# Product-key stage: gathered tiles at other slots, and the first gathered unit's lookups ahead of the dense ones

**Profiler page.** The page is one execution under the profiler, slowest core; times in us unless marked ns, Lnnn a source line. Parts: engine busy times, 40 slices in busy tenths (PEclk is TensorE's granted clock), DMA queues, the critical chain, the costliest instruction groups (busy, mean ns, idle before and its releaser), DMA issues. The chain is left out here.

```text
span 4561.5 us, 49587 instructions
## 1 busy us (share of the span) xinstructions
PE 3538.7 (78%) x13764; PEld 2091.5 (46%) x13871; DVE 3253.7 (71%) x7629; ACT 1868.2 (41%) x4058; POOL 1885.8 (41%) x1391
## 2 busy tenths in 40 slices
PE   4555777765899888899988888996538888888676
PEld 2223332333344434454443433554427776666664
DVE  5986788875999888234988842228988888888255
ACT  3765655631345444333554442321014444443311
POOL 0000688851477777242777773000013333333200
PEclk7775888875999999999999998995855555555555
DMA  0003000001122222110222220000000000000000
GB/s 23 0 1 75 1 1 1 1 6 45 53 71 73 70 74 70 26 32 23 72 72 75 71 77 26 0 1 25 0 14 0 0 0 0 0 0 0 4 7 10
DMA packets 68808, 125.68 MB, mean 28 GB/s; under 512 B 31156, under 2 KB 32886, under 8 KB 66936
## 3 DMA queue, kind: packets, MB, share of 16 engines
q0 software_dynamic: 32768, 67.17, 5.8%
q1 hardware_dynamic: 35832, 56.18, 4.3%
HBM read 122.75 MB, written 0.52 MB: 27 GB/s over the span
## 5 line engine op out<-in xcount | busy, mean ns | idle before, releaser
L2505 POOL DMA_INDIRECT pkm_got<-in_pk_rows,pkm_rows x1024 | 1090.5, 1065 | 620.0 <-issue 310.0
L2039 POOL TENSOR_TENSOR gat_e<-gat_e,gat_cnt 128x2048 f32<-128x2048 f32 x64 | 351.5, 5492 | 1151.8 <-DVE gat_e L2063 1151.8
L2590 PE MATMUL pkm_ps_l<-pkm_simT,pkm_pick 128*128 128x512 f32 x1024 | 563.7, 633 | 56.7 <-ACT pkm_e_now L2799 55.5
L2566 PE MATMUL pkm_ps_kv<-pkm_w_now,pkm_table 128*128 128x512 f32 x1024 | 535.5, 605 | 5.7 <-DVE pkm_w_now L3129 1.2
L1986 PE MATMUL gat_ps_a<-graph_feat,gat_turned 128*128 128x5 f32 x2048 | 431.0, 339 | 133.3 <-ACT gat_turned L2023 133.3
L2799 ACT ACTIVATE pkm_e_now<-pkm_ps_l 128x512 f32<-128x512 f32 x512 | 304.2, 594 | 528.7 <-PE pkm_ps_l L2590 483.8
L1986 PEld LDWEIGHTS gat_ps_a<-graph_feat,gat_turned 128*128 128x128 f32 x2048 | 431.5, 315 | 161.2 <-ACT gat_turned L2023 160.4
L3129 DVE SCALAR_TENSOR_TENSOR pkm_w_now<-pkm_ps_m,pkm_e_now 128x512 f32<-128x512 f32 x512 | 349.6, 683 | 216.8 <-ACT pkm_e_now L2799 135.2
L1084 PE MATMUL treeo_ps<-tree_w,treeo_x_now 128*128 128x512 bf16 x1504 | 368.6, 406 | 130.3 <-DVE treeo_handed L1147 116.6
L2780 ACT ACTIVATE pkm_got<-pkm_got,pkm_weight 128x128 f32<-128x128 f32 x1024 | 325.7, 393 | 175.4 <-DMA pkm_got<-in_pk_rows,pkm_rows 175.1
L1104 ACT ACTIVATE treeo_by_act<-treeo_ps,tree_gates 128x64 f32<-128x64 f32 x1280 | 279.6, 332 | 207.5 <-PE treeo_ps L1084 176.8
(11 more groups left out here) (658 smaller groups left out, 6701.7 us busy)
## 6 DMA issues: line engine op xcount, KB each, us to landing
pkm_table<-in_pk_table SPq DMA_DIRECT2D x128, 256.0 KB, 2.8
pkm_got<-in_pk_rows,pkm_rows POOLq DMA_INDIRECT x1024
gate_raw<-in_tree_w SPq DMA_DIRECT2D x16, 512.0 KB, 8.6
pkm_pick<-in_pk_pick SPq DMA_DIRECT2D x1, 2048.0 KB
conv_ids<-in_ids SPq DMA_DIRECT2D x2, 512.0 KB, 6.5
emb_pos<-in_positions SPq DMA_DIRECT2D x1, 1024.0 KB
keys_src<-in_edges SPq DMA_DIRECT2D x1, 1024.0 KB
keys_dst<-in_edges SPq DMA_DIRECT2D x1, 1024.0 KB
```

Of the source, the lines that this page charges most:

```text
L2039: g.tensor_tensor(e1[:, hd, :], e2[:, hd % 2, :], cnt[:, r, :], ALU.mult).then_inc(weighted, 1)
L2505: g.indirect_dma_start(got[:, q % GOT_RING, k, :], None, d["pk_rows"], bass.IndirectOffsetOnAxis(ap=rows[:, r, i, k:k + 1].bitcast(U32), a ...
L2566: pe.matmul(ps_kv[:, seg % 2, :], table[:, n // PIECE % RING, n % PIECE, :], w_now[:, n % 2, :], start=(c == 0), stop=(c == CHUNKS - 1)).t ...
L2590: pe.matmul(ps_l[:, n % 2, :], pick[:, c, :], simT[:, u % 2, hh, :], start=True, stop=True).then_inc(l_made, 1)
```

**Starting point.**

- time, median of 3 runs: 4561.88 us (4561.78 to 4562.86)
- the profiled execution: time / span: 4563.27 us / 4561.5 us
- busy PE / DVE / ACT / POOL (whole kernel): 78% / 71% / 41% / 41%
- indirect gathers (L2505): x1024, mean 1065 ns, 1090.5 us busy
- slot multiply on VectorE (L3129): x512, mean 683 ns
- slot matmuls (L2590, L2566): x1024 each, 633 and 605 ns

**Computes.**

```python
q = (x @ Wq_pk).reshape(b, n, P, HEADS, DIM_KEY).transpose(2, 0, 1, 3, 4)
sim = jnp.einsum('pbnhd,pkhd->pbnhk', q, pk_keys)
scores, idx = jax.lax.top_k(sim, PK_TOPK)                    # 16 of 64, twice
index = idx[0][..., :, None] + (idx[1] * NUM_KEYS)[..., None, :]
score = scores[0][..., :, None] + scores[1][..., None, :]
final_scores, pk_idx = jax.lax.top_k(score, FINAL_TOPK)      # 16 of 256
final_indices = jnp.take_along_axis(index, pk_idx, axis=-1)
final_scores = jax.nn.softmax(final_scores, axis=-1)
...
k = jnp.einsum('bnhk,bnhkd->bnhd', final_scores, keys_table[ind])
v = jnp.einsum('bnhk,bnhkd->bnhd', final_scores, values_table[ind])
out = causal_attention((x @ Wq) * DIM ** (-0.5), k, v)
return out @ Wo
```

**Change tried.** The steps of gathered unit 0 are run before those of dense unit 0, ahead of slot 0, and the similarities of unit 1 are made there too; unit 0 has 109 steps between its slots where it had 169. The dense slots take up 26 tiles (first batch) and 27 (second) in place of 27 and 31, from slot 4 on, every 8 slots with five and four places left out. The attention takes the other 6 and 5, from its slot 1 on every 8 slots, where it took 5 and 1 from slot 8 on every 12. The wait before a turned tile in the attention is for another count to suit. What is computed is the same.

```diff
-        lead = GATHER_QUANTA if self.first else 0
+        lead = 0
...
-        if self.first:
-            self.queries.update({1: (0, 1), 14: (1, 1)})
...
-EVENT_START = (28, 4)
-EVENT_EVERY = 8
-EVENTS_A = (27, 31)
 EVENTS = 32
-EVENT_B_START, EVENT_B_EVERY = 8, NP
+EVENT_LAGS = 10
+GAPS = ((2, 8, 14, 20, 26), (9, 15, 21, 27))
+
+
+def event_slots(b):
+
+    first = (4, 4)[b]
+    return [at for j, at in enumerate(range(first, SLOTS_B - EVENT_LAGS, 8)) if j not in GAPS[b]]
+
+
+EVENT_SLOTS = [event_slots(b) for b in range(B)]
+EVENTS_A = [len(at) for at in EVENT_SLOTS]
+EVENT_B_START, EVENT_B_EVERY = 1, 8
...
 def due(n, lag):
 
-    b = n // SLOTS_B
-    at = n % SLOTS_B - EVENT_START[b] - lag
-    if at < 0 or at % EVENT_EVERY or at // EVENT_EVERY >= EVENTS_A[b]:
-        return None
-    return b * EVENTS + at // EVENT_EVERY
+    b, at = n // SLOTS_B, n % SLOTS_B - lag
+    return b * EVENTS + EVENT_SLOTS[b].index(at) if at in EVENT_SLOTS[b] else None
...
                         if due_b(b, slot, 9) is not None:
-                            pe.wait_ge(y_kept, 2 * e)
+                            pe.wait_ge(y_kept, 2 * e - (k < 3) + (k >= 8))
                             turn_gathered(due_b(b, slot, 9))
...
             for hh in range(2):
                 turn_similarities(0, hh)
+            for kind in range(2):
+                for part in range(3):
+                    query(kind, 1, part)
...
             exp_gaps(0)
+            exp_gaps(1)
             log_sums(0)
...
+            for kind in range(2):
+                for part in range(3):
+                    keep_query(kind, 1, part)
...
             def lookups(u):
-                if u == 0:
-                    yield from sparse(0)
                 if u + 1 < UNITS:
                     yield from dense(u + 1)
                     yield from sparse(u + 1)
...
             v.wait_ge(cleared, N_CLEARED)
+            assert sum(1 for _ in sparse(0)) == GATHER_QUANTA
             assert sum(1 for _ in dense(0)) == DENSE_QUANTA
```

More of the change, by code:

```diff
@@ L2322, in __init__ @@
         self.turns = (at + 2, at + 4)
-        self.exps_g = (after(lead + DENSE_QUANTA + 32),) + ((after(32),) if self.first else ())
+        self.exps_g = (after(lead + DENSE_QUANTA + 32),)
 PLANS = [Plan(u) for u in range(UNITS)]
-EVENT_START = (28, 4)
-EVENT_EVERY = 8
-EVENTS_A = (27, 31)
 EVENTS = 32
-EVENT_B_START, EVENT_B_EVERY = 8, NP
-def due(n, lag):
-    b = n // SLOTS_B
-    at = n % SLOTS_B - EVENT_START[b] - lag
-    if at < 0 or at % EVENT_EVERY or at // EVENT_EVERY >= EVENTS_A[b]:
-        return None
-    return b * EVENTS + at // EVENT_EVERY
+EVENT_LAGS = 10
[6 more added lines that the diff above has]
+EVENT_B_START, EVENT_B_EVERY = 1, 8
+def due(n, lag):
+    b, at = n // SLOTS_B, n % SLOTS_B - lag
+    return b * EVENTS + EVENT_SLOTS[b].index(at) if at in EVENT_SLOTS[b] else None
 def turned_by(n):
@@ L2807, in unit @@
                             keep_query(*plan.queries[k - 1 - 2 * part], part)
-                    if plan.first and k == plan.exps_g[1]:
-                        exp_gaps(1)
                     if k in plan.exps:
@@ L3008, in dense @@
                     if n == 1:
-                        v.wait_ge(exp_best, 1 if u == 0 else 2 * u + 1)
+                        v.wait_ge(exp_best, 2 if u == 0 else 2 * u + 1)
                         v.tensor_reduce(total[:, :], gap[:, :, :], AX.X, ALU.add).then_inc(z_ready, 1)
@@ L3064, in sparse @@
                     if i == 3:
-                        v.wait_ge(exp_best, 2 if g == 0 else 2 * g + 2)
+                        v.wait_ge(exp_best, 1 if g == 0 else 2 * g + 2)
                         tick(v.tensor_reduce(total[:, :], gap[:, :, :], AX.X, ALU.add))
```

**Effect.** The edit saved 1.7% of the run time.

The kernel after took 4484.32 us (4481.52 to 4488.02, 4 runs) against 4562.15 us (4561.78 to 4562.86, 4 runs): ratio 0.983, 95% interval 0.9813 to 0.9847, so 1.7% shorter and clear of the noise. The profiled spans are 4483.3 and 4561.5 us, 78.2 us apart.

| us | before | after | difference |
|---|---|---|---|
| kernel start to head | 1074.4 | 1078.9 | +4.5 |
| head | 56.2 | 131.5 | +75.3 |
| unit 0 | 194.9 | 155.6 | -39.3 |
| units 1 to 3 | 504.5 | 458.7 | -45.8 |
| first attention | 288.6 | 295.1 | +6.5 |

A forecast was written before the change was run, and what follows sets the result against it. The prediction took dense slots to be bound by waits for gathered tiles: -90 + 6 + 10 = -74, some 15 us more in the last unit, about -88; forecast 4474 us, range 4435 to 4515.

The forecast's parts named there:

- The main cause: Dense slots: gathering a tile takes 21.3 us, tables ask every 8 slots; 9.5 and 9.2 slots allow 2.24 and 2.32 us.
- 90 us by two thirds of VectorE's wait: Dense slots: two thirds of VectorE's 135.2 us wait for ScalarE's exponential counted as gained, -90 us.
- some 15 more in the last unit: Last unit, without lookups: some 15 us more gained if it runs at 2.2 us a slot.
- The early lead: Head: first gathers started before slot 0 give a lead of about three tiles, counted within the -90 us.
- The head: Head and unit 0: 60 lookup steps, 49 us, move about even; +6 us until the second group of similarities.
- The rival that had been named: Unit 0: TensorE holds the slots, 2.8 us a slot remains, 49 us not given back; 4590 us; slower 0.06.
- The attentions: Both attentions: one and four more tiles taken over, estimated 2 us each, +10 us.

**Why the prediction came out right, and where its terms were off.**

Forecast were 4474 us (4435 to 4515) by gathered tiles that no longer hold up the slots; measured were 4484.32. The direction and the cause hold. Two sizes were off, in opposite directions, and a lead that was counted in brought nothing by itself.

- **The main cause: the slots asked for a gathered tile faster than GpSimd can fetch one.** It was said that one tile takes 21.3 us to fetch, that the tables wanted one every 8 slots, and that 9.2 to 9.5 slots a tile would end the wait. With the wait gone, ScalarE's idle time for landed tiles fell from 175.1 to 1.5 us, VectorE's behind it from 135.2 to 11.0 us, and the units 1 to 7 became 125 us shorter. With the kernel before left as it was, but half the rows of each tile fetched, it took 4446.28 us, a ratio of 0.9749: the fetching itself was the limit. With the same number of tiles as after, but every 8 slots, the kernel took 4586.42 us, 102 us more than the changed one: the spacing is what counts. The 21.3 us were a little short, being read from one stretch of 100 us: a tile took 22.3 us where fetching never stopped, in the kernel before as well (29 tiles from 1181.9 to 1828.8 us). 8 slots of 2.42 us are 19.4 us, 9.2 and 9.5 slots 22.3 and 23.0 us. So the change stands right at this limit.

- **The size of that gain was put too low.** 90 us by two thirds of VectorE's wait, and some 15 more in the last unit, made 105; it was 125. The thought that VectorE and TensorE would take back a third of it was the term that was sized wrong: VectorE's wait for ScalarE fell by 124.2 us (135.2 to 11.0), and its wait for TensorE grew by only 22.3 (79.6 to 101.9). Its own work shrank too, which the sum left out: units 1 to 7 add up 47 tiles where they added up 54, at 2.7 us each some 19 us. How little that counts by itself is seen with half the rows fetched: all 54 tiles stayed, and units 1 to 7 were still 120 us shorter. With the waits gone the units ran at 2.4 us a slot with TensorE 95 to 98% busy, and the last one, with no lookups, at 1.9 and not 2.2 (158 us became 122). The sum counted that unit partly twice, since 52 of the 135.2 us stood in it. Its matmuls themselves had become shorter, see the section on the hardware.

- **The early lead by itself brought nothing.** It was said that gathers begun in the head would give a lead of about three tiles. With the head changed alone and the old tables, the kernel took 4606.54 us, 1% more than before: GpSimd filled its three buffers, then waited 102.8 us for the first to be used, and the slots waited for tiles as before (142.1 us of VectorE). With the new tables alone (the first batch's from slot 28 on) and the old head it took 4459.08 us, less than with both: the early start then saved 12 us in units 1 to 3, and cost 36 in the head and unit 0.

- **The head was the term that failed most: forecast +6 us, measured +36.** The prediction moved 49 us from unit 0 to the head, about even, and added 6 us for the second group of similarities. The head grew by 75.3 us: 51.1 for the 60 steps, 8.25 for those similarities, and 16.0 for the six query pieces of unit 1, which the diff plainly puts there and the sum left out; TensorE makes them ahead of slot 0, so no slot can begin before they are done. Unit 0 gave back only 39.3 of the 49 us. Two more tiles in it are little of that: with the head changed alone it adds up 4 tiles in place of 6, and took 154.1 us in place of 155.6. The rest is put down to TensorE, whose limit stood close below VectorE's: in the new unit 0 it is busy 48.52 of 50 us, VectorE 45.56. This is read from the busy shares, not tested. So the excess of 30 us is 2.1 for the steps, 2.3 for the similarities, 16.0 for the query pieces and 9.7 that unit 0 kept. The rival that had been named, a unit 0 that can't go below 2.8 us a slot because TensorE holds the slots, was right in kind, with 2.4 us in place of 2.8.

- **The attentions** were to cost 10 us by five more tiles, and took 6.5 and 2.8 us more. That is no proof of the reason: with half the gathers and the old tables the first attention was also 6 us longer.

In sum: -125 in the slots, +36 in the head and unit 0, +9 in the attentions, +2 outside the stage, -78 us. The 20 us by which the gain was put too low hid two thirds of the 30 us by which the head was, so that the forecast came within about 10 us is in part luck.

**What to carry to other kernels.**

Before spreading work over slots, compare two periods: what the producer needs for one item where it never stops (22.3 us here), and how often the consumer asks once it isn't held up (8 slots of 2.42 us). As long as the second is shorter, an earlier start buys no more than the ring of buffers holds (three tiles here, and by itself no time); a wider spacing, with the surplus served where the producer idles, takes the wait away. And a prologue is costed by its whole chain, the small hand-overs between two engines too, and by what the body can give back before its next limit.

**What the runs showed of the hardware.**

**Where the slots waited for tiles, TensorE's clock was lower too.** In the last unit before, with its waits, TensorE stood idle for 22 of 157 us, the granted clock was 0.91 of full speed, a mix of the two levels of 1.2 and 2.4 GHz, and 319 matmuls in the records were busy for 135.24 us. After, without the waits, it was 1.00, and 327 matmuls took 122.00 us. With half of each tile's rows fetched in the kernel before, it was 1.00 and 122.00 us as well; with the head changed alone, where the waits stayed, it was 0.92.

**An indirect gather takes GpSimd 0.94 us by itself and up to 2.1 us beside VectorE.** In the trace of the kernel after, the 105 gather issues that overlap no VectorE instruction take 943 ns in the mean and 947 at most; the 140 that overlap one of the lookups' 128x2048 bf16 products take 1303, and the 41 that begin within the first 0.3 us of such a product 1742. Long issues stand beside other VectorE work too: the longest, 2.13 us, overlaps none of these products. GpSimd, then VectorE, in the head of the kernel after (timeline):

```profile
1175.75 0.96 POOL L2509 DMA_INDIRECT pkm_got<-in_pk_rows,pkm_rows  x1 [0.30 <-issue]
1177.02 0.94 POOL L2509 DMA_INDIRECT pkm_got<-in_pk_rows,pkm_rows  x1 [0.31 <-issue]
1178.27 1.98 POOL L2509 DMA_INDIRECT pkm_got<-in_pk_rows,pkm_rows  x1 [0.30 <-issue]
```

```profile
1178.20 1.22 DVE L3031 TENSOR_TENSOR pkm_shared<-pkm_at_bf,pkm_iota 128x2048 bf16<-128x2048 bf16 x1
1179.46 1.23 DVE L3035 TENSOR_TENSOR pkm_shared<-pkm_shared,pkm_val 128x2048 bf16<-128x2048 bf16 x1
```

The gather that begins just after such a product has begun takes 1.04 us longer than one that stands alone. The Trainium skill's page "SBUF — State Buffer", section "Who interferes with whom", says that a VectorE instruction with two SBUF inputs contends with a GpSimd instruction that reads SBUF. The trace agrees with that, 0.94 against 1.98 us, as far as an overlap in time can show it: these products have both inputs in SBUF, and the gather has its row numbers (`pkm_rows`) there. No run took the products away, so the link is argued, not shown. 16 undisturbed issues with their 0.30 us gaps would make 19.9 us a tile; the 22.3 us in the slots were measured with VectorE at work.

**Issuing the gathers sets the pace, not moving the rows.** From 1400 to 1500 us in the kernel before, the DMA engines are busy for 0.30 of the time, while GpSimd issues one gather after another. The group of its gathers in that stretch (busy us, mean ns, idle before, releaser) shows that it waits for nothing else:

```profile
L2505 POOL DMA_INDIRECT pkm_got<-in_pk_rows,pkm_rows x75 | 77.2, 1029 | 22.9 <-issue 22.9
```

The Trainium skill's page "Perfetto Trace Analysis", section "DMA Instruction — SWDGE (GPSIMD)", says that such a record ends with the writing of the descriptors and not with the transfer. The share of 0.30 fits that, but no run here shows where the record ends.
